# Edge records, histogram and weight loads in one block, with 16-bit one-hots; block table and embedding product behind the rank sort's tail

### Which function is being tuned?

```python
h = jnp.maximum(_layernorm(x, axis=-1), 0.0)
x = x + _L0_gnn_ref(h, src, dst, edge_type_8, L0_gnn_edge_emb, ...)
h = jnp.maximum(_layernorm(x, axis=-1), 0.0)
x = x + _L1_gnn_ref(h, edge_attr_16, L1_gnn_W_msg, ..., src, dst)
h = jnp.maximum(_layernorm(x, axis=-1), 0.0)
x = x + _L2_gnn_ref(h, edge_index, edge_weight, ...)
h = jnp.maximum(_layernorm(x, axis=-1), 0.0)
x = x + _L3_gnn_ref(h, edge_index, ...)

def _L0_gnn_ref(features, edge_src, edge_dst, edge_type, edge_emb, ...):
    A = edge_emb[edge_type].reshape(-1, MSG_DIM, HID_DIM)
    msg = jnp.einsum('emh,eh->em', A, features[edge_src])
    m = jax.ops.segment_sum(msg, edge_dst, num_segments=n_nodes)
    ...
```

### What does the change do?

The records, the histogram, the weight loads and the first `normalise` become one block, `front`. Each index array arrives as two transfers (112 and 13 rows) with a semaphore of its own, and the edge features in ten double-buffered pieces instead of four. GpSimd and ScalarE fill record fields that VectorE filled. The histogram's one-hots are built from 16-bit values, laid out in pairs of columns, and the matmuls read every second element of them. The block table (`blk_hot`, `pair`), the split of the attention weights and the type table, in chunks of four node blocks, are put behind the loops inside `rank_and_scatter`. `weights` and `type_table` go away; the text of the weight loads is the same and is left out here.

```diff
+def front(nc, a, m):
+
+    W = EP - EP % 16
+    CH = 10
...
+            def edge_rows(dst, name, landed):
+                whole = a[name].rearrange("(p c) -> p c", p=EP)
+                sp.dma_start(dst[0:W, :], whole[0:W, :]).then_inc(landed, 16)
+                sp.dma_start(dst[W:EP, :], whole[W:EP, :]).then_inc(landed, 16)
+
+            def load_feat(c):
+                q = EC * D // CH
+                sp.dma_start(feat[0:W, c % 2, :], feats[0:W, c * q:(c + 1) * q]).then_inc(feat_in[c % 2], 16)
+                sp.dma_start(feat[W:EP, c % 2, :], feats[W:EP, c * q:(c + 1) * q]).then_inc(feat_in[c % 2], 16)
+
+            edge_rows(dst_i, "dst", dst_in)
+            sp.wait_ge(zeroed, 1)
+            with nc.allow_non_contiguous_dma(reason="rows of sixteen features"):
+                sp.dma_start(m.x[:, 0:NB - 1, :], a["x"][0:(NB - 1) * P, :].rearrange("(b q) d -> q b d", q=P)).then_inc(x_in, 16)
+                sp.dma_start(m.x[0:TAIL, NB - 1, :], a["x"][(NB - 1) * P:N, :]).then_inc(x_in, 16)
+            edge_rows(src_i, "src", src_in)
+            edge_rows(typ_i, "edge_type_8", typ_in)
+            edge_rows(wgt, "edge_weight", wgt_in)
+            load_feat(0)
+            load_feat(1)
+            sp.wait_ge(hole_s, 6)
+            holes = m.slots[0:SLOTS, :].rearrange("(p c n) k -> p c (n k)", p=P, n=32)
+            sp.dma_start(holes, hole[:, None, :].to_broadcast([P, NT // 32, 32 * REC])).then_inc(holes_s, 16)
+            sp.dma_start(m.slots2[0:SLOTS2, :].rearrange("(p c n) k -> p c (n k)", p=P, n=64),
+                         hole2[:, :, :].rearrange("p n k -> p (n k)")[:, None, :].to_broadcast([P, NT2 // 64, 128])).then_inc(holes_s, 16)
+            for c in range(2, CH):
+                sp.wait_ge(feat_free, c - 1)
+                load_feat(c)
...
+            sp.wait_ge(zeroed, 6)
...
+            sp.wait_ge(loaded, 16 * n)
...
+            pool.iota(chan[:, :], pattern=[[1, D], [0, D]], base=0, channel_multiplier=0,
+                      allow_small_or_imprecise_dtypes=True).then_inc(marks, 1)
+            pool.iota(row_i[:, :], pattern=[[0, 1]], base=0, channel_multiplier=1).then_inc(marks, 1)
+            for t in (m.gru_i, m.gru_h, m.mlp2, m.conv_w[0], m.conv_b[3]):
+                pool.memset(t[tuple(slice(None) for _ in t.shape)], 0.0).then_inc(zeroed, 1)
+            pool.memset(m.ht[:, :], 1.0).then_inc(rec, 1)
+            pool.memset(edges[:, :, ONE], 1.0).then_inc(rec, 1)
+            pool.memset(edges[:, :, FIELDS + LOE], 0.0).then_inc(rec, 1)
+            pool.wait_ge(src_in, 32)
+            pool.tensor_copy(edges[:, :, FIELDS + SRC], src_i[:, :]).then_inc(rec, 1)
+            pool.tensor_scalar(edges[:, :, FIELDS + SRCC], src_i[:, :], -float(CENTRE), None, ALU.add).then_inc(rec, 1)
+            pool.tensor_scalar(edges[:, :, FIELDS + TIX], src_i[:, :], 8.0, None, ALU.mult).then_inc(rec, 1)
+            pool.wait_ge(typ_in, 32)
+            pool.tensor_copy(typ_f[:, :], typ_i[:, :]).then_inc(rec, 1)
+            pool.wait_ge(rec, 7)
+            pool.tensor_tensor(edges[:, :, FIELDS + TIX], edges[:, :, FIELDS + TIX], typ_f[:, :], ALU.add).then_inc(rec, 1)
...
+            dve.wait_ge(consts, 3)
+            nc.vector.tensor_copy(iota2[:, :, :], m.iota_row[:, :, None].to_broadcast([P, P, 2])).then_inc(pairs_s, 1)
...
+            dve.wait_ge(dst_in, 32)
...
+            nc.vector.tensor_copy(hi16[:, :, :], tmp_i[:, :].rearrange("p (j s) -> p s j", j=NS)).then_inc(pairs_s, 1)
+            nc.vector.tensor_copy(lo16[:, :, :], tmp2_i[:, :].rearrange("p (j s) -> p s j", j=NS)).then_inc(pairs_s, 1)
+            dve.wait_ge(pairs_s, 3)
+
+            def one_hot16(value, s, columns, out):
+                shape = [EP, NS // 2, columns, 2]
+                now = value[:, bass.ds(s, 1), :].rearrange("p o (j t) -> p (o j) t", t=2)
+                return nc.vector.tensor_tensor(out, now[:, :, None, :].to_broadcast(shape),
+                                               iota2[0:EP, None, 0:columns, :].to_broadcast(shape), ALU.is_equal)
+
             with dve.Fori(0, SC // 2) as i:
                 for h in range(2):
                     dve.wait_ge(used_d[h], i + 1)
-                    one_hots(nc.vector, hot_lo, hot_hi, m.lo_f, m.hi_f, 2 * i + h, h).then_inc(hot_d[h], 1)
+                    one_hot16(lo16, 2 * i + h, P, hot_lo[:, h])
+                    one_hot16(hi16, 2 * i + h, NB, hot_hi[:, h]).then_inc(hot_d[h], 1)
+
+            dve.wait_ge(x_in, 32)
+            nc.vector.tensor_reduce(mean[:, :], m.x[:, :, :], AX.X, ALU.add).then_inc(nstep, 1)
...
+            dve.wait_ge(nstep, 2)
+            nc.vector.tensor_tensor(m.h[:, :, :], m.x[:, :, :], mean[:, :, None].to_broadcast(wide), ALU.subtract).then_inc(nstep, 1)
...
+        @block.scalar
+        def _(act):
+            act.wait_ge(dst_in, 32)
+            nc.scalar.copy(m.key_f[:, :], dst_i[:, :]).then_inc(floats, 1)
+            act.wait_ge(mid, 1)
+            nc.scalar.copy(m.hi_f[:, :], tmp_i[:, :]).then_inc(floats, 1)
+            act.wait_ge(mid, 2)
+            nc.scalar.copy(m.lo_f[:, :], tmp2_i[:, :]).then_inc(floats, 1)
+            nc.scalar.copy(edges[:, :, FIELDS + LO], tmp2_i[:, :]).then_inc(fields_s, 1)
+            nc.scalar.copy(edges[:, :, FIELDS + KEY], dst_i[:, :]).then_inc(fields_s, 1)
...
+            act.wait_ge(wgt_in, 32)
+            nc.scalar.copy(edges[:, :, FIELDS + WGT], wgt[:, :]).then_inc(fields_s, 1)
+            for c in range(CH):
+                act.wait_ge(feat_in[c % 2], 32 * (c // 2 + 1))
+                nc.scalar.copy(edges[:, c * EC // CH:(c + 1) * EC // CH, 0:D],
+                               feat[:, c % 2, :].rearrange("p (c d) -> p c d", d=D)).then_inc(feat_free, 1)
+            act.wait_ge(var_s, 2)
+            nc.scalar.activation(var[:, :], var[:, :], ACT.Sqrt, bias=eps[:, 0:1], scale=1.0 / D).then_inc(root_s, 1)
...
+            pe.wait_ge(keys, 3)
+            for k, what in enumerate((m.key_f, m.hi_f)):
+                pe.wait_ge(floats, k + 1)
+                for g in range(8):
+                    last = nc.tensor.transpose(turned[:, k, g // 4, g % 4, 0:EP], what[:, 100 * g:100 * g + 100], m.ident[0:EP, 0:EP])
+                last.then_inc(turned_s, 1)
             with pe.Fori(0, SC // 2) as i:
...
-                        last = nc.tensor.matmul(by_dst[:, j * P:(j + 1) * P], hot_hi[:, h, j, :], hot_lo[:, h, j, :],
-                                                start=False, stop=True, skip_group_check=True)
+                        last = nc.tensor.matmul(by_dst[:, j * P:(j + 1) * P], hot_hi[:, h, j // 2, :, j % 2],
+                                                hot_lo[:, h, j // 2, :, j % 2], start=False, stop=True, skip_group_check=True)
...
-        turns = SC // 2
+        turns, chunks = SC // 2, [(c, min(4, NB - c)) for c in range(0, NB, 4)]
+        turned, table, prod = ps("turned", [D, 4 * P]), ps("table", [P, 4, P]), sb("prod", [P, NB, P])
+        past = hi_row[:, :, :, :].rearrange("b h j p -> b (h j p)")[:, 0:NT]
+        blk_f = key_row[0:1, :, :, :].rearrange("o h j p -> o (h j p)")[:, 0:NT]
+        w_part = picked[0:K17, 0:6, :].rearrange("k j l -> k (j l)").bitcast(BF16)[:, 0:3 * 512].rearrange("k (c n) -> k c n", c=3)
+        ones = sb("ones", [NB, 1])
...
+            sp.wait_ge(w_s, 4)
+            for r, (_, k) in enumerate(PARTS):
+                sp.dma_start(m.w6[r * K17:(r + 1) * K17, :], w_part[:, k, :]).then_inc(w_out, 16)
+            typed = m.typed.rearrange("(b q t) d -> q b (t d)", q=P, t=8)
+            for n, (c, w) in enumerate(chunks):
+                sp.wait_ge(prod_s, n + 1)
+                sp.dma_start(typed[:, c:c + w, :], prod[:, c:c + w, :]).then_inc(typed_s, 16)
+            sp.wait_ge(typed_s, 16 * len(chunks))
+            sp.wait_ge(w_out, 16 * len(PARTS))
...
+            nc.vector.memset(ones[:, :], 1.0).then_inc(past_s, 1)
+            nc.vector.tensor_scalar(past, m.iota_tiles[0:NB, :], m.start[:, 1:2], None, ALU.is_ge).then_inc(past_s, 1)
+            nc.vector.tensor_copy(w_part[:, 0, :], m.w_all[:, :]).then_inc(w_s, 1)
+            dve.wait_ge(past_s, 2)
+            nc.vector.scalar_tensor_tensor(m.blk_hot[:, :], m.iota_tiles[0:NB, :], m.start[:, 0:1], past, ALU.is_ge,
+                                           ALU.subtract)
+            dve.wait_ge(w_s, 1)
+            nc.vector.tensor_tensor(m.w_all[:, :], m.w_all[:, :], w_part[:, 0, :], ALU.subtract).then_inc(w_s, 1)
+            dve.wait_ge(blk_s, 1)
+            t = NT // 2
+            nc.vector.tensor_scalar(blk_f.rearrange("o (a t) -> o a t", a=2), blk_ps[:, :, 0:t], float(NB - 1), None,
+                                    ALU.min).then_inc(pair_s, 1)
...
+            for n, (c, w) in enumerate(chunks):
+                dve.wait_ge(table_s, n + 1)
+                nc.vector.tensor_copy(prod[:, c:c + w, :], table[:, 0:w, :]).then_inc(prod_s, 1)
...
+            for n, (c, w) in enumerate(chunks):
+                act.wait_ge(turned_s, n + 1)
```

(152 more changed lines are left out.)

157 lines of the change are left out of this document (17 added, 140 removed).

### Where does the old version spend its time?

One profiled execution on the slowest core, in us unless ns is written; L12 is line 12 of the kernel. 1 busy time (PEld: TensorE's weight loads), 2 busy tenths in 40 slices (PEclk: granted clock), 3 DMA queues, 4 the chain that ended last, 5 costly groups with the idle time before them and its releaser, 6 DMA issues. The chain is left out here.

```text
span 8090.9 us, 120571 instructions
## 1 busy us (share of the span) xinstructions
PE 5735.0 (71%) x33629; PEld 3894.9 (48%) x33630; DVE 5932.4 (73%) x11485; ACT 1608.0 (20%) x2672; POOL 4326.6 (53%) x4145
## 2 busy tenths in 40 slices
PE   3544443474444688886999998455488699999999
PEld 2433332364444455554555555244244466666555
DVE  5766665483333899998999998899400488888898
ACT  0011110011100455553222221143000122222000
POOL 0477776677776677774677777000000477777000
PEclk9999999555555899998999999699899555555899
DMA  2122222331112333334211111122444311112000
GB/s 101 47 62 63 64 64 47 106 77 37 36 37 36 72 84 84 84 82 57 49 44 43 44 44 37 39 110 84 169 181 170 127 32 31 32 32 30 0 0 1
DMA packets 486790, 514.23 MB, mean 64 GB/s; under 512 B 249566, under 2 KB 392806, under 8 KB 476107
## 3 DMA queue, kind: packets, MB, share of 16 engines
q1 hardware_dynamic: 343198, 446.64, 17.8%
q0 software_dynamic: 132160, 43.32, 6.0%
q10 hardware_dynamic: 11232, 21.73, 0.9%
HBM read 415.02 MB, written 96.22 MB: 63 GB/s over the span
## 5 line engine op out<-in xcount | busy, mean ns | idle before, releaser
L1298 POOL DMA_INDIRECT sh_ring<-node,sh_idx x832 | 859.0, 1032 | 1488.7 <-DVE sh_idx L1935 1229.7
L1547 POOL DMA_INDIRECT slots<-sm_rec,sm_row x832 | 898.6, 1080 | 388.7 <-issue 209.1
L1374 POOL DMA_INDIRECT mx_ring<-node,mx_idx x832 | 862.2, 1036 | 322.3 <-issue 248.1
L949 POOL DMA_INDIRECT mid_ring<-typed,mid_idx x832 | 872.9, 1049 | 258.5 <-issue 253.2
L438 POOL DMA_INDIRECT slots<-rank_staged,rank_row_i x800 | 827.8, 1035 | 284.9 <-issue 261.0
L416 PE MATMUL rank_found<-rank_next_sb,rank_hot_hi_t 25*125 25x128 f32 x1600 | 374.3, 422 | 616.2 <-ACT rank_next_sb L398 612.0
L1657 PE MATMUL sm_sums<-sm_both,sm_hot 128*128 128x512 f32 x1664 | 787.7, 596 | 0.4 <-DVE sm_both L1578 0.2
L1154 PE MATMUL mid_sums<-mid_ring,mid_hot_d 128*128 128x17 f32 x1664 | 391.8, 375 | 455.2 <-DMA mid_ring<-typed,mid_idx 442.8
L416 PEld LDWEIGHTS rank_found<-rank_next_sb,rank_hot_hi_t 25*125 25x125 f32 x1600 | 347.4, 324 | 641.9 <-issue 637.5
L1154 PEld LDWEIGHTS mid_sums<-mid_ring,mid_hot_d 128*128 128x128 f32 x1664 | 383.3, 313 | 471.9 <-issue 471.9
L2175 PE MATMUL srl_sums<-srl_outer,srl_hot_lo 128*128 128x400 f32 x1664 | 561.5, 501 | 7.4 <-DVE srl_outer L2157 7.4
(11 more groups left out here) (406 smaller groups left out, 12861.0 us busy)
## 6 DMA issues: line engine op xcount, KB each, us to landing
strips<-near SPq DMA_DIRECT2D x76, 1600.0 KB, 10.3
mx_far<-far_row SPq DMA_DIRECT2D x208, 256.0 KB
rank_key_row<-key_rows SPq DMA_DIRECT2D x100, 488.3 KB
near<-adj_whole SPq DMA_DIRECT2D x175, 256.0 KB, 2.0
sm_low<-low_row SPq DMA_DIRECT2D x208, 128.0 KB
sh_low<-low_row SPq DMA_DIRECT2D x104, 256.0 KB, 3.3
feat_t<-mid_out ACTq DMA_DIRECT2D x104, 204.0 KB
mx_feat<-feat_t SPq DMA_DIRECT2D x208, 102.0 KB
```

The lines of the kernel that those rows point to most:

```text
L949: pool.indirect_dma_start(ring[:, n % DEEP, j, 0:D], None, m.typed, bass.IndirectOffsetOnAxis(ap=idx[:, t:t + 1], axis=0)).then_inc(gather ...
L1298: pool.indirect_dma_start(ring[:, h, j, :], None, table, bass.IndirectOffsetOnAxis(ap=idx[:, h, j:j + 1], axis=0)).then_inc(part, 16)
L1374: pool.indirect_dma_start(ring[:, n % DEEP, j, :], None, m.node40, bass.IndirectOffsetOnAxis(ap=idx[:, t:t + 1], axis=0)).then_inc(gathere ...
L1547: pool.indirect_dma_start(m.slots2, bass.IndirectOffsetOnAxis(ap=row2[:, t:t + 1], axis=0), rec2[:, t, :], None).then_inc(ordered, 16)
```

### What were the times without the change?

| what | us |
|---|---|
| median of 3 runs | 8085.39 |
| lowest and highest run | 8075.77, 8088.75 |
| span of the profiled execution | 8090.9 |
| records, first block (0 to 112.7) | 112.7 |
| histogram loop (112.7 to 257.0) | 144.3 |
| rest of the histogram block (257.0 to 271.2) | 14.2 |
| rank sort and scatter (271.2 to 1388.7) | 1117.5 |
| weights, normalise, type table (1388.7 to 1456.4) | 67.7 |
| busy over the span: VectorE, TensorE, GpSimd, ScalarE | 5932.4, 5735.0, 4326.6, 1608.0 |

### What happened to the run time?

Run time went down by 2.6%.

The changed kernel takes 7873.6 us (median of 4 runs, 7867.0 to 7873.85) against 8083.34 us before on the same chip: a ratio of 0.9737, 95% interval 0.9726 to 0.9749, 209.7 us less. The forecast was 7883 us, with 7855 to 7915 as its range. The profiled executions differ by more, 8090.9 - 7871.5 = 219.4 us, and all that follows in stages is read from these two.

What follows compares the result with a forecast made beforehand. The prediction took TensorE to pace the histogram loop and GpSimd's scatters the sort. Front 140 us less and tail 62 us less make 202: 8085 - 202 = 7883 us, between 7855 and 7915.

Steps and rivals of the forecast that it cites:

- Transfers fit beside the loop: Front block: transfers worth 54 us of all DMA engines and 15 us of weights fit beside the histogram loop.
- The loop starts at 10 us: Front block: the histogram loop starts when the destinations have landed, estimated at 10 us.
- TensorE paces the loop at 1.05 us a step, 105 us in all: Histogram loop: VectorE needs some 0.8 us a step, TensorE 0.94, say 1.05 with waits, or 105 us.
- The reading of every second element as the danger: Histogram matmuls: strided reads might make a step 3.6 us, the loop 255 us longer, time near 8138; slower had chance 0.01.
- 8 us of counts and 6 of normalising behind the loop: End of the front block: 8 us of counts and 6 us of normalising follow the histogram loop.
- the forecast 131: End of the front, before the sort: near 131 us instead of 271, 140 us less.
- The tail overruns the scatters by 5 us: Between rank sort and message pass: moved work overruns GpSimd's scatters by some 5 us; 67.7 becomes 5, 62 us less.

### Why was the prediction right, and which steps missed?

**The main cause.** The changed kernel is 209.7 us faster, and the larger part of that is overlap: the first 271 us and the 68 us behind the sort were stages one after the other, each with most engines idle, and are now under each other. The rest is a cheaper step of the histogram loop and transfers that take less time. In the profile the histogram loop starts 94 us earlier (18.8 us instead of 112.7), is 54 us shorter, and 63 us are gained behind the sort. Runs that changed single parts show it. With the loop held until the transfers were done the kernel took 53.0 us more (7912.8 against 7859.9 us). With the 16-bit one-hots alone put into the old kernel it took 57.4 us less (8019.2 against 8076.7 us); with f32 one-hots put back into the new one the sort started 52.4 us later. With the tail back in a block of its own that block lasted 28.4 us, of which the changed kernel shows 2.9; the whole time rose by 16 to 22 us by the ratios, with intervals that overlap. The rest is by subtraction and was not run alone: 39 us of transfers and records that take less time, and some 39 us of weight loads and normalising that now lie under the front block. In the old kernel these two stages, with the split of the attention weights, took 37.7 us (1388.7 to 1426.4).

**Transfers fit beside the loop: right.** The prediction put 69 us of transfers beside a loop that ends near 115. ScalarE's last feature copy ended at 70.8 us, SyncE's last weight load was issued at 88.7 us, and the loop ended at 108.6. With f32 one-hots in the same block the sort started 52.4 us later, so the loop and not the transfers sets the block's end.

**The loop starts at 10 us: missed, it was 18.8.** The destinations were there at 4.9 us, when ScalarE's first copy of them began. VectorE was not: a cast of 128x256 elements that takes 0.22 us without GpSimd at work took 8.01 us beside three GpSimd fills. Held behind VectorE's casts, GpSimd no longer stretched it (1.03 us) and the loop started at 7.9 us; the sort then started only 4.4 us earlier, as the loop, now beside GpSimd's work, took 96.3 us instead of 89.9. The prediction had counted nothing for GpSimd's new fills beside VectorE's casts. The Trainium skill, page "SBUF — State Buffer", section "Who interferes with whom", says that VectorE's casts and tensor-scalar operations can take a second pair of ports that it shares with GpSimd, and that the one that comes second waits until the other is done; the trace agrees that the cast was held, 8.01 us against 0.22, and it was held past all three fills: it ended at 10.28 us, the third fill at 10.14.

**TensorE paces the loop at 1.05 us a step, 105 us in all: missed, it was VectorE at 0.85 us, and 89.9 us.** The 0.94 us a step behind that forecast came from sixteen matmuls in 1.88 us, a row of TensorE at its slow pace. After the first steps, two of whose one-hots were stretched beside GpSimd's work (0.91 and 2.33 us instead of 0.26), the steps ran just so: two in 2.1 us, with VectorE waiting, at a granted clock of 0.50, the 1.2 GHz level, from 25 to 30 us. TensorE was busy there for 4.55 of 5 us, and then the clock rose to 1.00, the 2.4 GHz level. From 31.2 us on eight matmuls take 0.63 us, TensorE waits again, and VectorE's two one-hots set the step. The old kernel's VectorE took 1.41 us a step and left TensorE idle for 0.38 us in each, and behind the first pair of steps its matmuls stayed at 1.03 us per eight to the end of the loop:

```profile
250.28 1.03 PE L277 MATMUL hist_by_dst<-hist_hot_lo,hist_hot_hi 125*25 125x128 bf16 x8 [0.38 <-DVE hist_hot_hi L218]
```

With f32 one-hots put back into the new block they stayed at 1.03 us too; with the 16-bit one-hots alone in the old kernel they changed to 0.63 us after eight steps. So the cheaper one-hot brought the faster matmuls with it, and 15 us were gained that the sum did not have.

**The reading of every second element as the danger: it cost nothing.** At the slow pace sixteen such matmuls take 1.88 us, as sixteen contiguous ones did. The 3.6 us a step that the prediction set against it came from no row.

**8 us of counts and 6 of normalising behind the loop:** 7.9 and 3.7 us. The start 9 us late, the loop 15 us shorter and this made the sort start at 120.5 us instead of the forecast 131.

**The tail overruns the scatters by 5 us: right in kind, and 2.9 us in size.** Sort and tail took 1121.9 us where the sort alone had taken 1117.5, an overrun of 4.4. But the sort's own length varies by about 5 us, and a second execution of the changed kernel took 1117.0 for both, so that match is luck. The steadier measure is from the start of the last scatter to the next block: 3.98 us in the kernel before, 6.87 and 6.91 in the two executions of the changed one, 2.9 us more.

**Sum.** Forecast 202 us less, measured 209.7 by the medians and 219.4 between the two profiled executions, of which the one before lies 7.6 us above its median. By stages the front gave 10.7 us more than forecast: misses of 9 and 15 us in opposite directions, 2 us behind the loop, and 2 us by which the prediction's own terms (10, 105, 8 and 6) fall short of the 131 that it used. That the late start and the faster loop partly cancel is luck. The tail gave 1 us more; and 5.3 us lie in stages that the change leaves alone, within the scatter of the runs (8075.77 to 8088.75 us before).

### What carries over to other kernels?

Before a duration is carried over to a loop that will run at another rate, look at which pace TensorE had in that row, and whether it paused in it; a loop that VectorE feeds with pauses may show the slow matmul, and lose it once it is fed faster. Work given to an idle GpSimd was not free for VectorE here (a cast of 0.22 us took 8.01): put it where VectorE is not on the path. Stages that each keep one engine or the DMA busy are worth putting under each other, and holding the one back by a wait on the other shows in one run how much of the gain is overlap, here 53.0 us.

### What did the runs show of the hardware?

The granted clock of a row and the pace of the matmuls need not go together at the start of a run. In the kernel before, the clock reads 1.00 through the whole histogram loop, yet eight matmuls take 1.03 us, as at 0.50 in the changed kernel. With the 16-bit one-hots alone the clock reads 1.00 from 115 to 124 us as well, while sixteen take 1.88 us. In the run with f32 one-hots put back into the new block, three executions read a mean clock of 0.896 and one 0.743, at 7912.1, 7908.2, 7919.1 and 7912.4 us: the time did not follow the reading. The durations tell the pace there.

Transfers of 125 rows with one buffer were slower than transfers split into 112 and 13 rows with two. Between its copies the old kernel waited 14.1 us for a piece of 1,600,000 bytes, 113 GB/s, at a DMA share of 0.28, that is 4.5 of 16 engines; in the changed kernel two pieces of 640,000 bytes pass in 6.3 us (one copy at 54.07 us, the next but one at 60.33), 204 GB/s, at a share of 0.80. Which part of that is the split and which the double buffer was not tried. The Trainium skill, page "DMA: Bandwidth & Descriptors", section "Why a DMA increments its semaphore by 16 and not by 1", says that a transfer runs on the largest number of engines up to 16 that divides the slowest dimension of both its sides, here its rows, so 5 for 125 rows and 16 for 112. The trace agrees in direction: 4.5 engines' worth of work against a share of 0.80, and 113 against 204 GB/s.
